# Attention values summed 64 wide in two column halves, with the second value matrix applied afterwards, and the attention work written out in a new order

**Profile.** One profiled execution on the slowest core, in us unless ns is written; L12 is line 12 of the kernel. 1 busy time (PEld: TensorE's weight loads), 2 busy tenths in 40 slices (PEclk: granted clock), 3 DMA queues, 4 the chain that ended last, 5 costly groups with the idle time before them and its releaser, 6 DMA issues.

```text
span 214.2 us, 4783 instructions
## 1 busy us (share of the span) xinstructions
PE 204.7 (96%) x1405; PEld 180.1 (84%) x1405; DVE 149.7 (70%) x358; ACT 128.2 (60%) x305; POOL 139.1 (65%) x230
## 2 busy tenths in 40 slices
PE   4999999999999999999999899999999999999894
PEld 4787988889787799799888699999999999988893
DVE  2996969968768668797886467776677666665563
ACT  2385886877656666775685736654445544666741
POOL 3456693960088888888870028898888988973400
PEclk9999999999999999999999999999999999999999
DMA  5899999996037112811823742233333231000996
GB/s 152 250 369 350 234 285 169 201 196 275 3 65 207 37 52 52 220 53 37 207 64 54 57 91 79 67 81 92 88 93 80 73 96 52 19 3 15 316 276 183
DMA packets 33191, 28.35 MB, mean 132 GB/s; under 512 B 8819, under 2 KB 29306, under 8 KB 32528
## 3 DMA queue, kind: packets, MB, share of 16 engines
q1 hardware_dynamic: 30640, 23.82, 45.2%
q0 software_dynamic: 2528, 4.24, 6.3%
HBM read 14.33 MB, written 10.50 MB: 116 GB/s over the span
## 4 chain that ended last, share of the span: by engine, by line
PE 87%; DVE 4%; POOL 2%; ACT 2%; issue 2%; DMA 1%; DVEq 0%; ACTq 0%
PE acc L1347 14%; PE acc L1433 10%; PE big L1154 8%; PE big L1156 8%; PE big L1155 8%; PE mid L1328 7%; PE acc L1214 6%; PE mid L1422 5%; PE big L1315 5%; PE big L1312 4%; PE big L1347 2%; PE mid L1184 2%; PE mid L1294 2%; PE acc L1175 2%; POOL rows L448 2%
## 5 line engine op out<-in xcount | busy, mean ns | idle before, releaser
L498 POOL DMA_INDIRECT y_rows<-y,slot_info x47 | 47.0, 1001 | 23.6 <-ACT y L1121 15.9
L464 POOL DMA_INDIRECT scratch<-rows,slot x32 | 33.8, 1056 | 17.8 <-DVE slot L727 12.7
L1347 PE MATMUL acc<-vr_all,pt 128*128 128x128 f32 x246 | 35.4, 278 | 0.6 <-ACT pt L1048 0.4
L1347 PEld LDWEIGHTS acc<-vr_all,pt 128*128 128x128 f32 x246 | 31.6, 191 | 2.0 <-issue 1.6
L879 DVE COPY eht<-mid 128x512 f32<-128x512 f32 (+1 forms) x24 | 16.3, 681 | 22.2 <-PE mid L1422 22.2
L777 DVE TENSOR_REDUCE negmax<-big 128x1 f32<-128x128 f32 (+7 forms) x32 | 23.9, 755 | 10.6 <-PE big L1315 10.3
L1048 ACT COPY pt<-mid 128x512 f32<-128x512 f32 (+3 forms) x48 | 22.8, 478 | 14.2 <-PE mid L1328 13.7
L1036 ACT ACTIVATE prob<-big,negmax 128x128 f32<-128x128 f32 (+7 forms) x32 | 23.8, 744 | 10.9 <-DVE negmax L777 10.7
L1121 ACT COPY y<-acc 128x256 f32<-128x256 f32 (+1 forms) x24 | 8.8, 368 | 33.2 <-PE acc L1433 33.2
L1433 PEld LDWEIGHTS acc<-wed,eht 128*128 128x128 f32 x188 | 24.4, 191 | 2.0 <-issue 0.2
L1433 PE MATMUL acc<-wed,eht 128*128 x188 | 24.9, 275 | 0.0
(11 more groups left out here) (140 smaller groups left out, 453.5 us busy)
## 6 DMA issues: line engine op xcount, KB each, us to landing
we_raw<-w_gate_up SPq DMA_DIRECT2D x4, 1024.0 KB, 11.3
scratch<-blank SPq DMA_DIRECT2D x1, 3120.0 KB, 28.7
xe<-scratch SPq DMA_DIRECT2D x24, 130.0 KB, 2.3
q_raw<-qk_all SPq DMA_DIRECT2D x8, 256.0 KB
k_raw<-qk_all SPq DMA_DIRECT2D x8, 256.0 KB
wed<-w_down SPq DMA_DIRECT2D x1, 2048.0 KB, 32.3
expert_out<-y_rows SPq DMA_DIRECT2D x8, 256.0 KB, 5.1
out<-res SPq DMA_DIRECT2D x7, 256.0 KB, 3.2
```

What stands on the lines that cost most here:

```text
L464: pool.indirect_dma_start(scratch, bass.IndirectOffsetOnAxis(ap=slot[:, t:t + 1], axis=0), rows[:, t, :], None).then_inc(row_sent[t % FLY] ...
L498: pool.indirect_dma_start(y_rows, bass.IndirectOffsetOnAxis(ap=slot_info[:, t, 0:1].bitcast(U32), axis=0), y[p % NY][:, t % 2, :], None, b ...
L1347: last = pe.matmul(weighed(b, g, r), pt[n % 2][:, cols], v, start=kb == 0 and (r == 0 or own_bank), stop=True, skip_group_check=True)
```

**Starting point.**

| | before |
|---|---|
| median of 3 runs | 216.12 us (216.02 to 216.22) |
| the profiled execution, its own time | 216.35 us |
| its span in the trace | 214.2 us |
| TensorE matmul (PE) busy | 204.7 us, 96% |
| VectorE (DVE) busy | 149.7 us, 70% |
| ScalarE (ACT) busy | 128.2 us, 60% |
| GpSimd (POOL) busy | 139.1 us, 65% |
| PE's share of the chain that ended last | 87% |
| granted TensorE clock | 0.9 or more of full speed in all 40 slices |

**Computes.**

```python
xn = layernorm(x)                                   # (4, 1024, 128)
q, k = xn @ w_q, xn @ w_k                           # 64 wide
attn = softmax(causal(q @ k.T * 64 ** -0.5))
values = (xn @ w_v1) @ w_v2                         # 128 -> 64 -> 128
shared = (silu(xn @ w_gate.T) * (xn @ w_up.T)) @ w_down.T
expert = (up * silu(gate)) @ down_proj[e]           # gate, up = score * xn @ gate_up_proj[e]
out = x + attn @ values + shared + expert
```

**Modification.**

- w_v1 and w_v2 are no longer multiplied into one matrix: the kept values are 64 wide, `vr_all` has 80 columns a tile and not 144, and the logits of a group fit one bank and one copy.
- `weigh` is one matmul a step, with the values (128x64) as weights and up to 512 columns of `pt` streamed. Even key blocks sum into partitions 0 to 63 of `acc`, odd ones into 64 to 127.
- The sum is copied to a new tile `mixed` (ScalarE or VectorE), and `to_output` multiplies its 128x128 blocks with w_v2, stacked twice, which adds the two halves. There are 32 such blocks.
- `pt` has four buffers and not two. All attention work on TensorE, VectorE and ScalarE is written out in one list each, in a new order.
- `weights_lo` on GpSimd goes in 16 pieces of 128 columns, one after every second row transfer and four at the end, and not in 32 pieces of 64.
- 20 warm-up transposes instead of 18; `ws_raw` is waited for after the first transposes of x. w_v2 is loaded to a tile of its own.
- In the last half batch, `mixed` is copied in two pieces, and four output blocks, each in a half bank of its own, are added one by one.

```diff
-    VR = P + NE
+    VR = KD + NE
-            pe.wait_ge(ws_loaded, 16)
-            pe.matmul(mid[1][:, 0:P], ws_raw[0:KD, V10:V10 + P], ws_raw[0:KD, V20:V20 + P], ...)
             transpose_x(0)
             warm_up(6)
-            pe.wait_ge(v12_kept, 1)
+            pe.wait_ge(ws_loaded, 16)
             project_logits(0)
...
     def weigh(b, *steps):
-                v = flat(vr_all[:, bass.ds(b * BT + kb, 1), 0:P])
-                for r in range(c0 // P, GT):
-                    cols = slice(r * P, (r + 1) * P)
-                    last = pe.matmul(weighed(b, g, r), pt[n % 2][:, cols], v, start=..., stop=True, ...)
+                    half = kb % 2 * KD
+                    pe.matmul(acc[g][half:half + KD, c0:GC], flat(vr_all[:, b * BT + kb:b * BT + kb + 1, 0:KD]),
+                              pt[n % PTS][:, c0:GC], start=kb < 2, stop=True, skip_group_check=True
+                              ).then_inc(pv_done, 1)
+            def to_output(b, g, r):
+                keys = KD if g == 0 and r == 0 else P
+                return pe.matmul(weighed(b, g, r), mixed[g][0:keys, r * P:(r + 1) * P], wv2[0:keys, :], start=True,
+                                 stop=True, skip_group_check=True)
...
+            def keep_mixed(b, g):
+                act.wait_ge(pv_done, FIRST + b * STEPS + (STEPS if g else GT))
+                act.copy(mixed[g][:, :], acc[g][:, :]).then_inc(mixed_kept[g], 1)
...
-            phase_c(first_half, second_half)
+            weigh(0, 0, 1, 2, 3)
+            transposes(0, 4, 5)
+            scores(1, 0, 1, 2)
+            transposes(0, 6)
+            weigh(0, 4, 5)
+            transposes(0, 7)
+            scores(1, 3)
+            outputs(0, 0)
...
+            weigh(3, 8, 9, 10, 11)
+            last_output(0)
+            last_output(1)
+            last_output(2)
+            last_output(3)
...
-                weights_lo(t)
+                if t % 2 and t // 2 < PIECES - BEHIND:
+                    weights_lo(t // 2)
+            for n in range(PIECES - BEHIND, PIECES):
+                weights_lo(n)
```

More of the change, by code:

```diff
@@ L242, in repeat @@
             return ap[:, None, :].to_broadcast([ap.shape[0], n, ap.shape[1]])
[L244 to L265, removed]
         def live(p):
@@ L327, in _ @@
             load_raw(S)
-            with sp.Fori(1, B - 1) as b:
-                col = sp.snap((b + 1) * S)
+            for b in range(1, B - 1):
+                sp.wait_ge(q_lo_ready, 2 * b + 2)
                 sp.wait_ge(k_lo_ready, FIRST + 2 * b + 2)
-                load_raw(col)
+                load_raw((b + 1) * S)
             sp.wait_ge(experts_ready, 1)
@@ L768, in _, with row_max, highest_score @@
             split_q_lo(0, 0)
[L769 to L774, removed]
+            def row_max(b, *tiles):
+                for i in tiles:
+                    highest_score(b, i)
+            def highest_score(b, i):
                 dve.wait_ge(s_done, FIRST + b * BT + i + 1)
@@ L809, in add_attention @@
                         in1=r, op0=ALU.mult, op1=ALU.add)
[L810 to L849, removed]
-                    if b == B - 1:
-                        for g in DVE_ORDER[BG:-1]:
-                            add_returned(g)
-                    return
-                split_k(following, 0)
-                split_q_lo(following, 0)
-                add_attention(b, 0)
-                row_max(following, 0)
-                split_q_lo(following, 1)
-                row_max(following, 1)
-                split_k(following, 1)
-                for i in range(2, BT - 2):
-                    row_max(following, i)
-                    if i < BT - 3:
-                        weights_lo(3 * b + i + 2)
@@ L866, in between, with add_last @@
-            def between(p):
-                if p == 4:
-                    split_q_lo(B - 1, 0)
-                if p == 6:
-                    split_q_lo(B - 1, 1)
-            phase_c(first_half, second_half)
+                last.then_inc(att_added[g], 1)
+            def add_last(t):
+                if t == 0:
+                    dve.wait_ge(last_summed, DVE_ORDER.index(B * BG - 1) + 1)
+                    dve.wait_ge(rden_ready, FIRST + B)
+                dve.wait_ge(last_out, t + 1)
+                r = flat(res[:, NT - GT + t:NT - GT + t + 1, :])
+                dve.scalar_tensor_tensor(out=r, in0=weighed(B - 1, 1, t), scalar=rden[:, GT + t:GT + t + 1],
+                                         in1=r, op0=ALU.mult, op1=ALU.add).then_inc(last_added, 1)
@@ new lines, in _ @@
+            hidden(NG - 2, 1)
+            split_q_lo(0, 1)
+            add_shared(NG - 3)
+            hidden(NG - 1, 0)
+            hidden(NG - 1, 1)
+            row_max(0, 0, 1, 2, 3)
+            weights_lo(4)
+            weights_lo(5)
+            add_shared(NG - 2)
+            row_max(0, 4, 5, 6)
+            weights_lo(6)
+            row_max(0, 7)
+            split_k_hi(1, 0)
+            split_q_lo(1, 0)
+            split_k_lo(1, 0)
+            split_k_hi(1, 1)
+            sums(0)
@@ new lines, in _ @@
+            add_shared(NG - 1)
+            row_max(1, 0)
+            split_k_lo(1, 1)
+            row_max(1, 1)
+            split_q_lo(1, 1)
+            row_max(1, 2, 3)
+            add_attention(0, 0)
+            row_max(1, 4, 5, 6)
+            split_k_hi(2, 0)
+            row_max(1, 7)
+            keep_mixed(0, 1)
+            split_k_lo(2, 0)
+            split_q_lo(2, 0)
+            add_attention(0, 1)
+            sums(1)
+            split_k_hi(2, 1)
+            row_max(2, 0)
@@ new lines, in _ @@
+            weights_lo(7)
+            row_max(2, 1)
+            weights_lo(8)
+            split_k_lo(2, 1)
+            row_max(2, 2)
+            split_q_lo(2, 1)
+            row_max(2, 3)
+            add_attention(1, 0)
+            row_max(2, 4)
+            name_experts(0)
+            row_max(2, 5, 6)
+            name_experts(1)
+            keep_mixed(1, 1)
+            row_max(2, 7)
+            weights_lo(9)
+            name_experts(2)
+            add_attention(1, 1)
+            weights_lo(10)
@@ L908, in rows_lo @@
                                   flat(xeh[q][:, 0:n, :]).bitcast(F32), ALU.subtract).then_inc(xel_ready, 1)
-            def drain(p):
-                if p == NP - 1:
-                    row_max(B - 1, 0)
-                    row_max(B - 1, 1)
-                    row_max(B - 1, 2)
-                if p == NP:
-                    row_max(B - 1, 3)
             rows_lo(0, 0)
             rows_lo(1, 1)
-            phase_d(step, drain, between)
-            phase_e(first_half, second_half)
-            add_attention(B - 1, 1)
+            for p in range(NP - 2):
+                step(p, p % 2)
+            expert_hidden(22, 0)
+            keep_hidden(21, 1)
+            row_max(3, 0, 1)
+            expert_hidden(23, 1)
+            keep_hidden(22, 0)
+            row_max(3, 2)
+            keep_hidden(23, 1)
+            row_max(3, 3, 4, 5)
+            keep_mixed(2, 1)
+            row_max(3, 6, 7)
+            add_attention(2, 1)
+            add_returned(DVE_ORDER[0])
+            add_returned(DVE_ORDER[1])
+            sums(3)
+            add_returned(DVE_ORDER[2])
+            add_returned(DVE_ORDER[3])
+            add_returned(DVE_ORDER[4])
+            add_attention(3, 0)
+            add_returned(DVE_ORDER[5])
+            add_last(0)
+            add_last(1)
+            add_last(2)
+            add_last(3)
         @block.scalar
@@ L991, in _ @@
             act.wait_ge(ws_loaded, 16)
-            act.copy(wsh[:, :], ws_raw[:, QK0:DOWN0]).then_inc(ws_hi, 1)
-            act.wait_ge(v12_done, 1)
-            act.copy(ws_raw[:, V10:V10 + P], mid[1][:, 0:P]).then_inc(v12_kept, 1)
+            act.copy(wsh[:, :], ws_raw[:, QK0:V20]).then_inc(ws_hi, 1)
             keep_xt(0)
@@ L1026, in _, with exp, exponential @@
             load_table(ACT.Exp)
-            def exp(b, i):
+            def exp(b, *tiles):
+                for i in tiles:
+                    exponential(b, i)
+            def exponential(b, i):
                 act.wait_ge(max_ready, b * BT + i + 1)
@@ L1094, in between, with keep_pt @@
-            def between(p):
-                if p == 3:
-                    split_q_hi(B - 1, 0)
-                if p == 5:
-                    split_q_hi(B - 1, 1)
-            phase_c(first_half, second_half)
+            def keep_pt(b, *steps):
+                for n in steps:
+                    _, c0 = block_of(n)
+                    act.wait_ge(pt_done, FIRST + b * STEPS + n + 1)
+                    if b or n >= PTS:
+                        act.wait_ge(pv_done, FIRST + b * STEPS + n + 1 - PTS)
+                    act.copy(pt[n % PTS][:, c0:GC], mid[n % 2][:, c0:GC]).then_inc(pt_ready, 1)
@@ new lines, in _ @@
+            exp(0, 5)
+            keep_pt(0, 1)
+            exp(0, 6)
+            split_q_hi(1, 0)
+            keep_pt(0, 2, 3)
+            exp(0, 7)
+            keep_pt(0, 4, 5)
```

(130 more changed lines are left out.)

446 lines of the change are left out of this document (208 added, 238 removed).

**Estimate beforehand.** TensorE was taken to bound the attention, busy 19.5 and 19.9 of 20 us. The terms -9.6 + 7.1 - 2 - 0.7 + 1 summed to -4.2 us, about 212 us, with a range of 206.5 to 220 us.

**After the run.** Run time went down by 1.0%.

| | before | after |
|---|---|---|
| median | 216.13 us (19 executions) | 214.12 us (19 executions) |
| lowest and highest | 215.83, 217.47 us | 212.47, 216.44 us |
| ratio to before, 95% interval | | 0.9895 (0.9873 to 0.9916) |
| the profiled execution | 216.35 us, span 214.2 us | 212.74 us, span 211.0 us |
| PE, DVE, ACT, POOL busy | 204.7, 149.7, 128.2, 139.1 us | 200.0, 152.3, 127.5, 135.1 us |

The kernel is faster by 1% (2.3 us by the ratio, 2.0 us by the medians). The times of the changed kernel stand in two groups that go with the TensorE clock that was granted, as a share of full speed and as the mean of an execution, and the result can't be read without them. Nine have 0.988 to 0.992 and take 214.12 to 215.31 us (median 215.15).

A forecast was written before the change was run, and what follows sets the result against it.

The forecast's parts named there:

- The forecast's sum of -4.2 us: Whole kernel: value sums -9.6, outputs +7.1, logits -2, start -0.7, end and width changes +1 us, giving about 212 us.
- The value sums get 9.6 us less if the column halves overlap, otherwise nothing: TensorE's value sums, 32 us before: about 0.7 of the time if pieces in different column halves overlap, otherwise 32 us again.
- the forecast's bad case: Strongest way to slower: the column halves do not overlap, ending near 221.5 us, or 220 us if logits give 3.5.
- 3 slots in place of 4 for a pair: Value sums: an instruction overlaps the next only across halves, so a pair takes 3 slots, four pieces 5 for 8.
- Outputs cost 7.1 us: TensorE's added output products: 32 blocks at 0.22 us each, 7.1 us more.
- Narrower logits give 2 us: 64 logit instructions streaming 80 columns for 144: at most 3.5 us less by column count, taken as 2.
- The start loses a product and a copy, 0.7 us: Kernel start: one product and one copy fall away, 0.7 us less.
- The copy at the end and changes of width, 1 us: A copy of the last sum before the outputs, and possible costs of changing widths: 1 us more together.
- The order only has to keep the other engines ahead: Attention: TensorE's own time counts as long as the new order keeps the others ahead; no size given.
- GpSimd's wider pieces are off the path: GpSimd's wider pieces were claimed to be off the path, with no term in the sum.

**Why the forecast of 212 us was right in direction and range, and which of its terms were not.**

The forecast was 212 us, from 216.1; the median is 214.1 us, inside the range of 206.5 to 220. **The main cause of the gain** is the new order of the work, together with the narrower logits and GpSimd's wider pieces: with the value sums put back to single blocks of 128 columns and no outputs, and the rest of the change kept, the kernel took 213.9 us, from 216.2. Order, pieces and the four buffers of `pt` were not told apart there. The value sums in two column halves, which the forecast was about, pay for the outputs and 1.1 us more (212.7 us at full clock, which is the median of the nine executions whose mean granted clock is 0.995 or more); without their overlap the kernel took 223.5 us. **What kept the median at 214.1** is a new wait of 1.8 us ahead of the experts: in about half of the executions the mean clock is lower, and they take 2.4 us more (215.15 for 212.74).

The forecast's sum of -4.2 us was -1.5 for the new form (sums, outputs, end), -2.7 for logits and start, and nothing for the order. At full clock it was -3.4 us: about -1.1 for the form, -0.5 for logits and start, and -1.8 for the order with the pieces. So what logits and start did not give came, nearly in full, from a part that had no term. That the forecast lies within 0.7 us of these executions is luck.

Point by point:

- *The value sums get 9.6 us less if the column halves overlap, otherwise nothing.* Right as a condition, and too small in size: 32.9 us from start to start became 20.5 us, 12.4 us less, once two waits are left out that only follow a value sum (1.8 us ahead of the expert rows, 0.5 us for the copy at the end). With both kinds of blocks in one half it was 33.8 us, and the kernel took 223.5 us, where the forecast's bad case had 221.5. How they overlap was wrong. The forecast had one instruction overlap the next, 3 slots in place of 4 for a pair. The trace has a pair of 512-column steps in 1.01 us, and in one half it took 1.86 us, so both instructions of a step run beside both of the other. That the whole is not halved (20.5 for 33.8 us) has two reasons in the trace: each of the 19 groups of sums ends with a change of width, and an unequal pair takes as long as its wider step (512 and 384 columns 1.00 us, 512 and 512 1.01 us). The Trainium skill, TensorEngine Tiling (Array Packing), Tiling Modes, says that different tiles can execute in parallel and that a change of mode drains the engine. The 1.01 us agrees with the first; the 0.15 us named below for leaving the half width fits the second, though no trace shows the drain itself.
- *Outputs cost 7.1 us.* They cost 8.4 us. Four times the first output block contracts 64 rows and not 128, and the eight instructions take 1.28 us and not 0.89: 1.6 us for a block with half the work. With all at 128 rows the one execution at full clock took 210.6 us, 2.1 us less.
- *Narrower logits give 2 us.* Mis-sized: eight of them took 0.98 us and take 0.85 us at the group that the chain shows, 64 together from 8.0 to 7.4 us from start to start. An instruction with 80 columns takes 0.106 us, about what one with 128 takes (0.11). The forecast scaled by columns below the shortest row that it had.
- *The start loses a product and a copy, 0.7 us.* It lost next to nothing on the chain: x is loaded and normalized until 8.0 us before and 7.9 us now, and the first transposes start 0.13 us earlier. Logits and start together: 0.5 us at 60.3 us.
- *The copy at the end and changes of width, 1 us.* Mis-sized: between the last value sum and the last addition lay 0.38 us and now lie 2.2 us, so 1.8 us for the end alone. The copy (0.38 us), the first outputs (0.50 us) and four additions in a row stand behind a sum that must be whole first; before, each tile could be added when its own blocks were done. Leaving the half width costs 0.15 us (0.59 us for four transposes, not 0.44); for 19 groups that would be some 2.8 us, an estimate.
- *The order only has to keep the other engines ahead.* This step failed: the order had no term. With the order, logits and pieces alone, TensorE's last instruction ends at 207.7 us and not 211.2, and the new form of the sums brings only 0.4 us more (207.4; the rest of its 1.1 us lies behind TensorE's last instruction, where the kernel with the sums put back lets all four additions wait for the last sum). Added up from start to start, TensorE spends 1.5 us less at the transposes of the experts' rows (4.9 to 3.4 us), 1.2 us less at those of the probabilities (17.9 to 16.7), 0.6 us less at the scores (23.7 to 23.1) and 0.6 us less at the logits, and 1.2 us more at the value sums, where the new wait lies. The kernel before stood still for 1.0 us at the first expert rows (117.3 to 118.7 us) and about 0.4 us in the first expert step; the changed kernel has batch 2's outputs and sums to do there. Put back ahead of the experts, they cost 1.4 us at full clock.
- *GpSimd's wider pieces are off the path.* Wrong for the changed kernel, right for the one before. With pieces of 64 columns again it took 216.7 us, all of the gain gone: the last row transfer was issued at 109.4 us in place of 105.8, the first rows came 1.6 us later, and the clock was low in every one of ten executions. In the kernel before, the same wider pieces gave nothing that the interval shows (0.9987, 0.9967 to 1.0006), since TensorE had work up to 116.8 us.
- *The clock had no term.* In a trace of a slower execution, of the kernel with 128 rows in every output block, TensorE stands still for 2.6 us up to 112.5 us and is granted half the clock for the 3.4 us behind. No slower execution of the changed kernel itself was traced. With 14 unused transposes in that wait, five executions of five stayed at 0.996 or more, 212.8 to 213.9 us. With the experts named some 11 us earlier on VectorE, six of six took 212.15 to 212.8 us. Over all kernels, 2 of 89 executions had a low clock where the trace has a wait of at most 1.1 us, 16 of 39 with 1.7 to 1.9 us, 5 of 6 with 2.6 us and 10 of 10 with 3.9 us. Of the 2.4 us between the changed kernel's two groups the half clock explains about 1.7 us, an estimate; the other 0.7 us stays open.

At full clock the terms' errors nearly cancelled, and it was the clock that took the rest. Version by version the new limit moved on: from VectorE's naming to its weight differences, to GpSimd's last transfer. With naming, differences, pieces and row width all mended, and a short filler, the median was 211.1 us (0.9771 of before, 0.9733 to 0.9809). Why a part of those executions still have a low clock, without a wait ahead of the experts in their kernel's trace, stays open.

**What to carry to other kernels.**

When the busiest engine gets quicker ahead of a hand-over, follow the other chains to that hand-over (here GpSimd's last transfer and VectorE's naming) by their end times: one that had slack before may be what ends last now. Price a wait of TensorE by itself and by the clock behind it, and fill it or take it away. A matmul of few columns need not be shorter than one of 128, and a change of tile shape has a price of its own, so take both from the nearest row and not from the number of columns. A time added up from start to start holds the waits that follow, so take those out before it is compared with a forecast. A stretch of the chain on another engine is not yet a wait of TensorE: look at what TensorE does meanwhile. And give a new order its own experiment, with everything else put back.

**What the runs showed of the hardware.**

- Matmuls in the two column halves run beside each other in fp32: their first instructions start 6 ns apart, and two steps of 512 columns take 1.01 us, and 1.86 us in one half. A step of 512 and one of 384 columns take 1.00 us.
- A block with 64 rows among those with 128 costs 0.39 us more than one with 128 rows (1.28 us and 0.89 us for eight instructions).
- Four transposes behind a group of 64-column sums take 0.59 us, and 0.44 us elsewhere.
- Instructions of 80 and of 128 columns take nearly the same, 0.106 and 0.11 us.
- A wait of TensorE of 2.6 us, and one of 3.9 us, with TensorE busy all the time before and behind, was followed by 3.4 us at 1.2 GHz in the traces, from the end of the wait or 1.3 us behind it. With waits of 1.7 to 1.9 us some executions of a kernel had the low mean clock and others had not (10 of 19 in the changed kernel).
